# A planar layout in HBM for the input of a normalise, shift and blur kernel

### What does this kernel compute?

```python
def reference(x, L0_conv_offset):          # x: 32 x 384 x 64 x 64 f32
    return x + conv(_gn(x), L0_conv_offset)

def _gn(v, G=32, eps=1e-5):                # mean and variance of 12 channels x 64 x 64
    ...
    return ((g - m) / jnp.sqrt(s + eps)).reshape(v.shape)

def conv(inp, offset):
    off_round = round(offset)
    out = _displace(inp, off_round)        # each of 48 groups of 8 channels shifted, zeros outside
    frac = offset - off_round
    ...                                    # a 3x3 Gaussian for each group, moved by frac, sum 1
    return depthwise_conv_3x3(out, kern)
```

### What does the change do?

In HBM, a tile of x no longer has its 128 rows of 16 KB one after another. It is laid out as four planes; each plane has 4 KB of every row. The load still fills a row of 16 KB of SBUF, from four places that lie 512 KB apart. The host lays x out in this way before the launch. The stores are as before.

```diff
+PLANES = 4
...
-                sp.dma_start(tiles[:, slot(t), :], x[t]).then_inc(loaded[t], 16)
+                sp.dma_start(tiles[:, slot(t), :].rearrange("p (n e) -> p n e", n=PLANES),
+                             x[t].rearrange("n p e -> p n e")).then_inc(loaded[t], 16)
...
-            "x": laid.reshape(TILES, P, HW),
+            "x": laid.reshape(TILES, P, PLANES, HW // PLANES).swapaxes(1, 2).copy(),
```

### What does the profiler show before the change?

The page is one execution under the profiler, slowest core; times in us unless marked ns, Lnnn a source line. Parts: engine busy times, 40 slices in busy tenths (PEclk is TensorE's granted clock), DMA queues, the critical chain, the costliest instruction groups (busy, mean ns, idle before and its releaser), DMA issues.

```text
span 156.3 us, 1007 instructions; the slowest of 8 cores (152.3 to 156.3 us)
## 1 busy us (share of the span) xinstructions
PE 49.5 (32%) x296; PEld 31.5 (20%) x296; DVE 118.9 (76%) x202; ACT 79.1 (51%) x68; POOL 0.2 (0%) x4
## 2 busy tenths in 40 slices
PE   0000000310042401499998137999505100000000
PEld 0000000210042400444444134565305100000000
DVE  2008899996999589999999999999997699970000
ACT  3001300009999999959999979599303333000000
POOL 0000000000000000000000000000000000000000
PEclk9999999999999999999999755599975555555555
DMA  4999999999999999999999989999999999999970
GB/s 101 256 343 307 332 302 373 312 348 356 348 323 335 348 327 352 335 331 398 402 235 264 281 289 430 369 340 346 352 373 352 340 335 365 348 348 346 335 325 29
DMA packets 3755, 50.54 MB, mean 323 GB/s; under 512 B 545, under 2 KB 674, under 8 KB 674
## 3 DMA queue, kind: packets, MB, share of 16 engines
q1 hardware_dynamic: 3456, 50.33, 95.2%
q10 hardware_dynamic: 290, 0.10, 0.5%
HBM read 25.27 MB, written 25.17 MB: 323 GB/s over the span
## 4 chain that ended last, share of the span: by engine, by line
DVE 66%; issue 11%; DMA 7%; ACT 4%; DVEq 0%; ACTq 0%; another core or an unknown queue 0%
DVE tiles L670 17%; DVE pieces L572 14%; DVE tiles L666 12%; DVE work L651 8%; DMA work<-plan_row 7%; DVE work L645 7%; ACT work L443 3%; DVE mask L557 1%; DVE mean_var L579 1%; ACT shift L430 1%; DVE scale L611 1%; DVE apart L602 1%; DVE apart L599 1%; DVE var_i L604 0%; DVE nmean_g L597 0%
## 5 line engine op out<-in xcount | busy, mean ns | idle before, releaser
L417 ACT ACTIVATE unread<-tiles,nmean_i 128x4096 fp8e4<-128x4096 f32 x7 | 26.0, 3708 | 0.2
L670 DVE SCALAR_TENSOR_TENSOR tiles<-work,ratio,tiles 128x1568 f32<-128x1568 f32 (+13 forms) x20 | 25.1, 1254 | 0.5
L410 ACT ACTIVATE unread<-tiles 128x4096 fp8e4<-128x4096 f32 x7 | 25.2, 3606 | 0.2
L572 DVE BATCH_NORM_STATS2 pieces<-tiles 128x6 f32<-128x512 f32 x40 | 24.5, 679 | 0.4 <-DMA tiles<-x 0.3
L311 PE MATMUL nmean_ps<-nmean_i,mask 128*64 128x1 f32 x112 | 8.4, 222 | 47.8 <-DVE m_i L584 31.3
L311 PEld LDWEIGHTS nmean_ps<-nmean_i,mask 128*64 128x64 f32 x112 | 8.0, 180 | 48.6 <-DVE m_i L584 31.3
L443 ACT ACTIVATE work<-tiles,shift,scale 128x1536 f32<-128x1536 f32 (+7 forms) x12 | 17.5, 1456 | 0.4
L645 DVE SCALAR_TENSOR_TENSOR work<-work,ratio 128x1568 f32<-128x1568 f32 (+6 forms) x10 | 12.8, 1281 | 6.3 <-ACT work L443 5.9
L311 PE MATMUL var_ps<-var_i,mask 128*64 128x1 f32 x112 | 8.6, 244 | 27.7 <-DVE var_i L604 21.0
L423 ACT ACTIVATE std<-var_ps,tapsum_eps,tapsum 128x1 f32<-128x1 f32 x12 | 4.1, 341 | 23.8 <-PE var_ps L311 23.8
L350 PE MATMUL rowblur_ps<-work,spare 128*128 128x512 f32 (+1 forms) x24 | 13.6, 656 | 0.0
(11 more groups left out here) (40 smaller groups left out, 28.1 us busy)
## 6 DMA issues: line engine op xcount, KB each, us to landing
tiles<-x SPq DMA_DIRECT2D x12, 2048.0 KB, 37.2
out<-tiles SPq DMA_DIRECT2D x12, 2048.0 KB, 16.0
spare<-identity ACTq DMA_DIRECT2D x1, 64.0 KB, 17.2
table<-tables ACTq DMA_DIRECT2D x1, 36.0 KB
work<-plan_row ACTq DMA_DIRECT2D x1, 0.6 KB
```

Of the source, the lines that this page charges most:

```text
L410: nc.scalar.activation(unread[:], tiles[:, slot(t), :], ACT.Identity, scale=-1.0 / HW, accum_out=nmean_i[:, t:t + 1], saturate=False).then ...
L417: nc.scalar.activation(unread[:], tiles[:, slot(t), :], ACT.Square, bias=nmean_i[:, t:t + 1], accum_out=m2_i[:, t:t + 1], saturate=False). ...
L572: nc.vector.bn_stats(pieces[:, i, :], pieces_of(t)[:, i, :]).then_inc(pieces_done, 1)
L670: ins = nc.vector.scalar_tensor_tensor(y, b, ratio[:, (tap + 1) // 2, 2 * t + 1:2 * t + 2], y, ALU.mult, ALU.add)
```

### How long did it take before?

| what | value |
|---|---|
| time, median of 3 | 157.25 us (157.07 to 158.41) |
| time of the profiled execution | 158.13 us |
| its span (slowest core, 3) | 156.3 us |
| spans of the eight cores | 152.3 to 156.3 us |
| VectorE busy | 118.9 us (76%) |
| ScalarE busy | 79.1 us (51%) |
| TensorE busy | 49.5 us (32%) |
| bytes moved, mean rate | 50.54 MB, 323 GB/s |

### What did the forecast say?

The prediction took the kernel as bound by its DMA transfers where the change acts. From 157.25 us it took off 1.3 for better interleaving and added 0.4 for unhidden piece cost: 156.3 us, range 153.0 to 160.5.

### Did it help?

Run time went up by 1.2%.

The changed kernel takes 159.42 us (median of 4 runs, 159.05 to 159.77) where the kernel before takes 157.25 us. The ratio is 1.0116, with a 95% interval of 1.0083 to 1.0149: slower by a good 1%.

A forecast was written before the change was run, and what follows sets the result against it.

The forecast's parts named there:

- What bounds the kernel: Where the change acts, transfers bound the kernel: DMA engines busy throughout from 20 to 78 us and 130 to 148 us.
- The extra pieces hidden behind the memory: In the twelve loads, 4,608 added pieces cost at most 12.4 us unhidden; nearly all hidden by memory waits, leaving 0.4 us.
- The better interleaving: In the loads, finer pieces interleave better: 25.2 MB at 345 instead of 339 GB/s gives back 1.3 us.
- The earlier start of VectorE: At the start, small transfers VectorE awaits until 11.90 us may land a few us earlier; counted as nothing.
- The other side: In the loads, half the piece cost unhidden or the queue feeding late: about 163 us; slower by over 1%, chance 0.25.

### Why was the prediction right and wrong?

**What bounds the kernel: right.** The prediction said that the transfers bound it, with the DMA engines busy throughout. The engines were busy 95.2% of the span before and 94.9% after, and with the cut in the loads the time rose as their rate fell: 342, 330 and 315 GB/s between 20 and 70 us with pieces of 16, 4 and 2 KB.

**The extra pieces hidden behind the memory: wrong, and this is the step that turned the sign.** The prediction took the fixed cost of a piece as at most 43 ns (the mean time of a small packet on another queue), or 12.4 us if nothing hid it, and then allowed 0.4 us of it. The 0.4 was not worked out; its reason was that the engines reach 366 GB/s where loads and stores mix and only 343 and 336 in the pure loads, so that they wait on memory there. They do wait: by the packet records, a row of 16 KB took 763 ns on the mean and 611 ns at best, its floor. But the waiting didn't shrink when the engine's own work grew. With four pieces for each row the floor of a row went from 611 to 636 ns and its mean from 763 to 787 ns; the waiting stayed at 152 and 151 ns. With pieces of 2 KB it was 672, 819 and 147 ns. So nothing of the fixed cost was hidden in the loads, and it was 8.3 ns, not 43: 96 rows per engine x 25 ns = 2.4 us in place of 0.4. The price, five times too high, did little to the sum, since 97% of it was taken as hidden: with 8.3 ns and the same hiding the term would have been 0.1 us. What failed is the hiding.

The price could be read before the change, too. The 43 ns were a mean over packets that also waited; of those small packets, the ones of 288 bytes usually took 19 ns and the ones of 512 bytes 27 ns. And the 689 ns that the prediction gave each data packet was an average with 384 packets of 4 bytes in the same queue, which usually took 9 ns each; the 3072 packets of 16 KB took 761 ns.

**The main cause of the measured outcome** is this fixed time of a DMA engine per piece, 8 to 9 ns, added in full to the loads, in which the engines are always busy: 330 GB/s in place of 342, 2.2 us between the medians (159.42 and 157.25 us). With the pieces of a row side by side in HBM the kernel was as slow (1.0106 of before, interval 1.0068 to 1.0145), so the jumps of 512 KB aren't the main cause. With pieces of 2 KB it was 1.0399 of before. With whole rows in the loads and 4 KB pieces in the stores it was 1.0140, so it isn't a matter of reading HBM alone. With the first two loads whole it was 1.0153, so it isn't the start. The sum of 2.4 us should give the same loss on every core, and that isn't so. Over all executions the span rose by 1.8 us on the slowest core (155.9 to 157.7), but by only 0.8 us on the mean of the eight cores (154.7 to 155.5); with the pieces side by side it rose by 1.5 us on both. So the rate of the loads is explained in full, the time of the whole kernel only roughly. Not shown is where in the engine the 8 ns are spent, nor why the waiting for memory doesn't give way.

The Trainium skill, page "DMA: Bandwidth & Descriptors", section "Why small descriptors are slow (HBM only)", tells of a fixed overhead of an engine for each packet, about 3 cycles, on top of its bytes; by this rule the loss has the right sign and grows with the number of pieces, as the runs show. At the 850 MHz that the same page's section "Where 436 GB/s comes from" gives for the fabric, 3 cycles would be 3.5 ns, an estimate. The size measured here was 8.3 to 8.7 ns a piece, more than twice that, and the measurement decides.

**The better interleaving, 1.3 us given back: wrong.** No run shows such a gain. Between 20 and 70 us, with loads alone, the rate with the pieces of a row side by side or far apart was 333 and 330 GB/s, against 342.

**The earlier start of VectorE, worth nothing: right as far as is seen.** The small inputs came sooner and VectorE began at 8.17 us, not 11.90. It gave the time back waiting for tiles, 8.3 us in all where it had been 0.3. Before and after, each on its slowest core:

```profile
L572 DVE BATCH_NORM_STATS2 pieces<-tiles 128x6 f32<-128x512 f32 x40 | 24.5, 679 | 0.4 <-DMA tiles<-x 0.3
...
L574 DVE BATCH_NORM_STATS2 pieces<-tiles 128x6 f32<-128x512 f32 x40 | 24.5, 679 | 8.4 <-DMA tiles<-x 8.3
```

This line (572 before, 574 after) takes the statistics on VectorE; the last part of a row says how long the engine was idle before these instructions, here 0.4 and 8.4 us, nearly all of it for a load.

**The other side.** The prediction's rival was half of the cost unhidden, or a queue that feeds the engines late, at about 163 us. The first had the right mechanism with a price five times too high, since 43 ns was an average of whole small transfers and not the part that adds to a large one. The second isn't what happened: the issuing queue was indeed held (the eleven loads until 55.7 us, before until 18.7), but the share of the DMA engines between 20 and 70 us stayed at 0.99 or 1.00, on every core. With pieces of 2 KB it fell to 0.97 on two cores, and there a late queue isn't ruled out. The range of 153.0 to 160.5 us held the measured 159.42; the forecast of 156.3 was on the wrong side of the kernel before. That the range held has nothing to do with the hiding that was predicted; it held because the unhidden cost of a piece was small, which the prediction had not argued, and that is luck.

### What carries over to other kernels?

In a stage in which all DMA engines are busy, count the pieces and add their fixed time, here 8.3 to 8.7 ns each on one of sixteen engines, in full, as a first estimate; don't hide it behind memory waits because the rate is below its best. Read the fixed time by comparing the shortest packets of two sizes (159 ns x 4 against 611 ns), or from the shortest of the tiniest packets (9 ns for 4 bytes), not from the mean time of small transfers, which includes waiting. For such a kernel 16 KB pieces are worth 1% over 4 KB, and 4 KB about 3% over 2 KB.

### What did the runs show of the hardware?

The shortest packets of the three sizes, 84, 159 and 611 ns, lie on one line: about 8.5 ns and 0.0368 ns per byte. Small packets in the trace of the kernel before lie on it too: 9 ns for 4 bytes, 19 for 288, 27 for 512. That slope is 27.2 GB/s for an engine, 435 GB/s for sixteen. The Trainium skill gives this same ceiling, 435 GB/s, on the page "DMA: Bandwidth & Descriptors", section "Where 436 GB/s comes from", and the packets agree with it.

One thing moved with the order of places in HBM, though not in every run: how evenly two cores share. I took the difference of the spans of cores 0 and 1, 2 and 3, 4 and 5, 6 and 7, averaged over the pairs. It is 3.5 us in the four executions of the changed kernel (3.3 to 3.8) and 2.9 us with eight planes, but 1.3 us with the pieces side by side, and 1.2 us in eleven executions of the kernel before (0.2 to 1.9). Yet with the planes in ten of twelve loads, on the other chip, it was only 1.5 us in six executions, against 1.0 us for the kernel before there; so the planes alone may not make it. The spans of one such pair in the profiled execution of the changed kernel:

```profile
core 0: 153.3 us, clock 0.823
core 1: 157.3 us, clock 0.822
```

The side-by-side kernel has a slowest core about as late (157.4 us on the mean of its executions, 157.7 with the planes, 155.9 before), with even pairs. Whether the uneven sharing makes the slowest core of the changed kernel later, and what causes it, wasn't tried.
